# Three graph-convolution passes: psi two steps behind phi, the destination operand loaded feature-major, and gathered x rows stored once and reloaded

**Profiler page.** How to read it: one execution, slowest core, us unless ns; L and a number is a source line. 1 busy time by engine, 2 the same in 40 slices (tenths; PEclk the granted TensorE clock), 3 DMA queues, 4 the chain that set the end, 5 groups by cost and what they waited for, 6 DMA issues and landing times. The chain is left out here.

```text
span 9729.1 us, 137581 instructions
## 1 busy us (share of the span) xinstructions
PE 7399.8 (76%) x26703; PEld 4228.8 (43%) x26703; DVE 6304.2 (65%) x17950; ACT 4439.5 (46%) x9220; POOL 6230.4 (64%) x6994
## 2 busy tenths in 40 slices
PE   4565659999899998999899999996876667753332
PEld 3554544444344444444466666663333334431111
DVE  5777762222233334555589999997888889975554
ACT  3666653333333333555534444446773337752222
POOL 5777777777644345777555555547756556657777
PEclk7666669999999999999977667668996669985555
DMA  3333333333333333444422222216875559973332
GB/s 84 95 96 101 100 94 99 100 100 101 93 107 104 105 107 103 133 131 131 119 63 59 59 60 60 60 48 179 212 196 135 135 143 250 252 196 102 100 103 82
DMA packets 1741800, 1118.01 MB, mean 115 GB/s; under 512 B 311023, under 2 KB 1635564, under 8 KB 1741676
## 3 DMA queue, kind: packets, MB, share of 16 engines
q1 hardware_dynamic: 1573596, 853.37, 31.9%
q0 software_dynamic: 163072, 261.99, 11.2%
q10 hardware_dynamic: 5008, 1.32, 0.1%
HBM read 737.93 MB, written 387.86 MB: 116 GB/s over the span
## 5 line engine op out<-in xcount | busy, mean ns | idle before, releaser
L1215 DVE TENSOR_TENSOR_SCAN conv_total<-conv_mask,conv_total,bank 128x512 f32<-128x512 bf16 x291 | 372.3, 1279 | 1813.9 <-PE bank L1119 1099.1
L1408 PE MATMUL bank<-ident,gcn_summed 128*128 128x128 f32 (+1 forms) x1568 | 324.3, 344 | 1115.3 <-DVE gcn_summed L1558 1114.9
L1375 POOL DMA_INDIRECT gcn_src_rows<-t_x,gcn_at_src x784 | 810.9, 1034 | 238.4 <-issue 190.9
L1020 POOL DMA_INDIRECT conv_src_rows<-t_h,conv_at_src x784 | 747.8, 954 | 253.0 <-issue 196.2
L1508 ACT ACTIVATE gcn_y<-bank,gcn_b 64x512 f32<-64x512 f32 (+1 forms) x392 | 268.5, 685 | 1304.3 <-PE bank L1446 1304.3
L1408 PEld LDWEIGHTS bank<-ident,gcn_summed 128*128 128x128 f32 (+1 forms) x1568 | 202.4, 162 | 1426.0 <-issue 1176.2
L1164 ACT ACTIVATE conv_phi<-bank,phi_b 128x512 f32<-128x512 f32 x588 | 404.1, 687 | 787.9 <-PE bank L1106 787.9
L690 PE MATMUL bank<-wskip,node_x1T 128*128 128x128 f32 x784 | 305.2, 493 | 509.5 <-ACT node_x1T L720 509.5
L1090 PE MATMUL bank<-conv_mean,psi_w 128*128 128x512 f32 x1176 | 573.4, 610 | 103.8 <-DVE conv_mean L1220 103.0
L1105 PE MATMUL bank<-conv_srcT,w_src 128*128 128x512 f32 x1176 | 616.1, 606 | 19.9 <-issue 13.5
L1106 PE MATMUL bank<-conv_ownT,w_own 128*128 128x512 f32 x1176 | 602.8, 594 | 0.0
(11 more groups left out here) (321 smaller groups left out, 20981.1 us busy)
## 6 DMA issues: line engine op xcount, KB each, us to landing
conv_inv<-inv_count SPq DMA_DIRECT2D x294, 256.0 KB, 3.6
t_h<-node_h_rows SPq DMA_DIRECT2D x196, 256.0 KB
t_x<-node_x_rows SPq DMA_DIRECT2D x196, 256.0 KB
t_h<-conv_rows SPq DMA_DIRECT2D x196, 256.0 KB
conv_own_rows<-t_h SPq DMA_DIRECT2D x196, 256.0 KB, 3.8
gcn_own_rows<-t_x SPq DMA_DIRECT2D x196, 256.0 KB, 4.3
gcn_n_rows<-t_x SPq DMA_DIRECT2D x196, 256.0 KB
gcn_res_rows<-t_x SPq DMA_DIRECT2D x196, 256.0 KB, 3.5
```

The costliest lines, as they stand in the source:

```text
L1020: pool.indirect_dma_start(rows_[:, j * D:(j + 1) * D], None, table[:, :], bass.IndirectOffsetOnAxis(ap=index[:, j:j + 1], axis=0))\
L1375: pool.indirect_dma_start(src_rows[s][:, j * wide:(j + 1) * wide], None, table[:, :], bass.IndirectOffsetOnAxis(ap=at_src[u8][:, j:j + 1], ...
L1408: last = pe.transpose(b_agg[0:wide, j * P:(j + 1) * P], summed[s][:, j * wide:(j + 1) * wide], c.ident[:, :])
```

**Starting point.**

- time, median of 3 runs: 9731.73 us (9726.84 to 9748.63)
- the profiled execution: its time, its span: 9730.99 us, 9729.1 us
- PE busy: 7399.8 us (76%)
- DVE busy: 6304.2 us (65%)
- POOL busy: 6230.4 us (64%)
- ACT busy: 4439.5 us (46%)
- weights of phi's first layer in use (L1105): pass 0, pass 1, pass 2: about 1440 to 2650, to 3770, to 4850 us
- granted TensorE clock in the steady part of the three passes: 1.00
- share of the 16 DMA engines: pass 0, 1, 2: 0.37 to 0.40, 0.37 to 0.40, 0.48 to 0.51

**Task.**

```python
# 50,000 sorted-by-destination edge rows plus padding = 98 groups of 512 in the kernel
def mlp(h, w1, b1, w2, b2):
    return relu(h @ w1 + b1) @ w2 + b2

def conv(h, l):                                   # D = 128 features, hidden 256
    x_i, x_j = h[dst], h[src]
    m = mlp(concatenate([x_i, x_j - x_i], axis=1), phi_w1[l], phi_b1[l], phi_w2[l], phi_b2[l])
    agg = segment_sum(m, dst, num_segments=n) / deg
    return mlp(agg, psi_w1[l], psi_b1[l], psi_w2[l], psi_b2[l])

pr = x @ proj_w + proj_b
h = relu(conv(x, 0)) + pr
h = relu(conv(h, 1)) + h
x = layernorm(x + conv(h, 2))                     # L0, the three passes of this change
x = layernorm(x + attention(x, src, dst))         # L1
x = layernorm(x + two_weighted_gcn(x, ...))       # L2
x = layernorm(x + two_gcn(x, ...))                # L3
```

**Change tried.** The destination operand (x_i) of passes 1 and 2 is no longer loaded as rows and turned. Each of passes 0 and 1 also stores its result feature-major (`h1T`, `h2T`, 128 partitions by all columns), and the next pass loads 512 columns of it; as the rows that belong to no destination are no longer zeroed (the product with `place_mask` is gone), VectorE first clears them by the mask (`masked`) before the scan that spreads each destination's value. Pass 0 stores the x[dst] rows that it gathered into a table `xd`, and pass 2 loads them from there by plain DMAs in place of its second gather. psi of a group runs two steps after phi, in place of one, and its result is turned three steps after; the copy from PSUM to `rows` moves from VectorE to ScalarE. `ownT` and `hT` have four slots in place of two.

```diff
--- before.py
+++ after.py
+        t.h1T, t.h2T = (dram(f"t_{n}", [P, ROWS]) for n in ("h1T", "h2T"))
+        t.xd = dram("t_xd", [GROUPS * P, GROUP])
...
-        conv_pass(nc, a, c, e, r, t, bank, 0, a["x"], a["x"], e.src, False, t.h1, e.is_end)
+        conv_pass(nc, a, c, e, r, t, bank, 0, a["x"], None, e.src, False, t.h1, t.h1T)
         edge_scalars(nc, a, c, e, r, bank)
-        conv_pass(nc, a, c, e, r, t, bank, 1, t.h1, t.h1, e.src_at_end, True, t.h2, e.is_start)
-        conv_pass(nc, a, c, e, r, t, bank, 2, t.h2, t.h2, e.src_at_start, False, t.x1, e.is_end)
+        conv_pass(nc, a, c, e, r, t, bank, 1, t.h1, t.h1T, e.src_at_end, True, t.h2, t.h2T)
+        conv_pass(nc, a, c, e, r, t, bank, 2, t.h2, t.h2T, e.src_at_start, False, t.x1, None)
...
-def conv_pass(nc, a, c, e, r, t, bank, l, src_table, own_table, src_rows_at, backward, out_table, place_mask):
+def columns_of(table, g):
+
+    return table[:, bass.ds(g * GROUP, GROUP)]
+
+
+def partition_runs(table, g):
+
+    return table[bass.ds(g * P, P), :]
...
-                            wait_alone(sp, S["passed"], S["turned"], g - 3)
-                            sp.dma_start(tiles(own_rows[s][:, :]), group_rows(own_table, 0, at(g))).then_inc(S["own_in"][s], 16)
+                            wait_alone(sp, S["passed"], S["own_masked"], g - 3)
+                            sp.dma_start(own_rows[s][:, :], columns_of(own_columns, at(g))).then_inc(S["own_in"][s], 16)
...
+                    g = live(i, 1)
+                    if g is not None and first_layer:
+                        s = (u - 1) % 4
+                        sp.wait_ge(S["own_in"][s], landed(g, s, 4, 16 * TILES))
+                        sp.dma_start(partition_runs(t.xd, g), own_rows[s][:, :]).then_inc(S["x_out"][s], 16)
+                    g = live(i, 2)
+                    if g is not None and last_layer:
+                        s = (u - 2) % 4
+                        wait_alone(sp, S["passed"], S["residual"], g - 3)
+                        sp.dma_start(x_rows[s][:, :], partition_runs(t.xd, g)).then_inc(S["x_in"][s], 16)
                     g = live(i, 6)
-                    if g is not None:
+                    if g is not None and not last_layer:
                         s = (u - 6) % 4
+                        wait_alone(sp, S["passed"], S["h"], g + 1)
+                        sp.dma_start(columns_of(out_columns, at(g)), hT[s][:, :]).then_inc(S["columns_out"][s], 16)
+                    g = live(i, 9 if last_layer else 7)
+                    if g is not None:
+                        s = (u - 9 if last_layer else u - 7) % 4
                         wait_alone(sp, S["passed"], S["rows"], g + 1)
                         sp.dma_start(group_rows(out_table, 0, at(g)), tiles(rows[s][:, :])).then_inc(S["stored"][s], 16)
...
+                            pool.wait_ge(S["x_out"][s], landed(g - 4, s, 4, 16))
...
-                    g = live(i, 2)
-                    if g is not None and last_layer:
-                        s, s8 = (u - 2) % 4, (u8 - 2) % 8
-                        if isinstance(g, int) and g == 0:
-                            stage_own(0, s8)
-                        wait_alone(pool, S["passed"], S["residual"], g - 3)
-                        if not isinstance(g, int) or g + 1 < GROUPS:
-                            stage_own(g + 1, (s8 + 1) % 8)
-                        wait_alone(pool, S["passed"], S["own_staged"], g + 1)
-                        gather(x_rows[s], at_own[s8], a["x"], S["x_in"], s)
...
                         pe.wait_ge(S["gathered"][u], landed(g, u, 4, 16 * TILES))
-                        pe.wait_ge(S["own_in"][u], landed(g, u, 4, 16 * TILES if first_layer else 16))
-                        wait_from(pe, S["own_done"], g)
                         wait_from(pe, S["src_done"], g)
-                        transpose_tiles(pe, b_src, src_rows[u], c)
-                        transpose_tiles(pe, b_own, own_rows[u], c).then_inc(S["turned"], 1)
-                    g = live(i, 1)
-                    if g is not None:
-                        s = (u - 1) % 2
+                        if first_layer:
+                            pe.wait_ge(S["own_in"][u], landed(g, u, 4, 16 * TILES))
+                            wait_from(pe, S["own_done"], g)
+                            transpose_tiles(pe, b_own, own_rows[u], c)
+                        transpose_tiles(pe, b_src, src_rows[u], c).then_inc(S["turned"], 1)
+                    g = live(i, 2)
+                    if g is not None:
+                        s = u % 2
...
-                    g = live(i, 2)
-                    if g is not None:
-                        s = u % 2
+                    g = live(i, 3)
+                    if g is not None:
                         pe.wait_ge(S["conv_act"] if last_layer else S["h"], g + 1)
                         wait_from(pe, S["residual"] if last_layer else S["rows"], g)
-                        transpose_tiles(pe, b_rows, convT[s] if last_layer else hT[s], c).then_inc(S["h_turned"], 1)
+                        transpose_tiles(pe, b_rows, convT[(u - 3) % 2] if last_layer else hT[(u - 3) % 4], c)\
+                            .then_inc(S["h_turned"], 1)
...
                         for h in range(HALVES):
-                            wait_from(pe, S["phi_act"], HALVES * g)
+                            wait_from(pe, S["phi_act"], HALVES * (g - 1) + h + 1)
                             pe.matmul(b_phi[h][:, :], c.w_src[l][:, h * P:(h + 1) * P], srcT[s][:, :], start=True, stop=False)
-                            pe.matmul(b_phi[h][:, :], c.w_own[l][:, h * P:(h + 1) * P], ownT[s][:, :],
+                            pe.matmul(b_phi[h][:, :], c.w_own[l][:, h * P:(h + 1) * P], ownT[u][:, :],
                                       start=False, stop=True).then_inc(S["phi_hid"], 1)
-                    g = live(i, 1)
-                    if g is not None:
-                        s = (u - 1) % 2
-                        pe.wait_ge(S["psi_act"], HALVES * g + HALVES)
-                        pe.matmul(b_conv[:, :], c.psi_w2[l][:, 0, :], psi[s][0][:, :], start=True, stop=False)
-                    g = live(i, 0)
-                    if g is not None:
-                        s = u % 2
-                        pe.wait_ge(S["phi_act"], HALVES * g + HALVES)
+                    g = live(i, 2)
+                    if g is not None:
+                        s = u % 2
+                        for h in range(HALVES):
+                            pe.wait_ge(S["psi_act"], HALVES * g + HALVES)
+                            last = pe.matmul(b_conv[:, :], c.psi_w2[l][:, h, :], psi[s][h][:, :],
+                                             start=(h == 0), stop=(h == HALVES - 1))
+                        if first_layer:
+                            last = pe.matmul(b_proj[:, :], c.proj_w[:, :], ownT[(u - 2) % 4][:, :], start=True, stop=True)
+                        last.then_inc(S["conv"], 1)
+                    g = live(i, 0)
+                    if g is not None:
+                        s = u % 2
                         wait_from(pe, S["summed"], g)
                         for h in range(HALVES):
+                            pe.wait_ge(S["phi_act"], HALVES * g + h + 1)
                             last = pe.matmul(b_msg[:, :], c.phi_w2[l][:, h, :], phi[s][h][:, :],
                                              start=(h == 0), stop=(h == HALVES - 1))
                         last.then_inc(S["msg"], 1)
...
-                    g = live(i, 1)
-                    if g is not None:
-
-                        s = (u - 1) % 2
-                        last = pe.matmul(b_conv[:, :], c.psi_w2[l][:, 1, :], psi[s][1][:, :], start=False, stop=True)
-                        if first_layer:
-                            last = pe.matmul(b_proj[:, :], c.proj_w[:, :], ownT[s][:, :], start=True, stop=True)
-                        last.then_inc(S["conv"], 1)
...
-                            wait_from(act, S["conv"], g - 1)
-                            act.copy(ownT[s][:, :], b_own[:, :]).then_inc(S["own_done"], 1)
-                    g = live(i, 1)
-                    if g is not None:
-                        s = (u - 1) % 2
+                            wait_from(act, S["conv"], g - 3)
+                            act.copy(ownT[u][:, :], b_own[:, :]).then_inc(S["own_done"], 1)
+                    g = live(i, 2)
+                    if g is not None:
+                        s = u % 2
                         wait_from(act, S["conv"], g - 1)
...
+                    g = live(i, 3)
+                    if g is not None and not last_layer:
+                        s = (u - 3) % 4
+                        act.wait_ge(S["h_turned"], g + 1)
+                        if not isinstance(g, int) or g >= 4:
+                            act.wait_ge(S["stored"][s], landed(g - 4, s, 4, 16))
+                        act.copy(rows[s][:, :], b_rows[:, :]).then_inc(S["rows"], 1)
...
-                    g = live(i, 1)
```

(138 more changed lines are left out.)

16 lines of the change are left out of this document (4 added, 12 removed).

**Forecast.** The prediction took TensorE to bound passes 1 and 2 at about 9.75 us a group and POOL's gathers to bound pass 0: 9732 - 147 - 118 + 15 = 9482 us, 8 in 10 between 9430 and 9570.

**Outcome.** The edit saved 3.4% of the run time.

The changed kernel takes 9402.65 us (median of 4 runs, 9400.76 to 9406.63) against 9733.73 us for the kernel before (median of 4 runs): ratio 0.9658, 95% interval 0.9642 to 0.9675.

The account below looks back on a forecast made before the run.

Parts of the forecast that it names:

- TensorE's wait for conv_mean goes: Passes 1 and 2: the lags make mean ready a step early, removing waits of 0.56 and 0.5 us a group.
- the wrong floor: Passes 1 and 2: TensorE's period was put at about 9.75 us a group after the change.
- Pass 1 was to take 9.75 us a group and gain 147 us: Pass 1: from 11.25 to about 9.75 us a group, 1.5 us x 98 = 147 us.
- 0.3 of remaining steps: Pass 1, TensorE: 0.3 us a group kept for steps, beside 8.6 of matmuls and 0.87 of eight transposes.
- The four own transposes: Pass 1: taking them off TensorE removes 0.44 us a group; pass 2 loses its own transposes too.
- Pass 2 was to come to the same 9.75 us and gain 118 us: Pass 2: from 10.96 to about 9.75 us a group, 1.2 x 98 = 118 us.
- POOL's eight gathers stood near the old period: Pass 2: eight gathers at 1.25 us each held POOL near 10.96 us a group; the change removes four.
- Pass 0 was to gain nothing: Pass 0: POOL's nine gathers a group, 9 x 1.25 us plus four copies, stay, so no gain.
- The prediction's way to a slower kernel: Pass 0: POOL's copies stretch, +2 us a group, and extra stores delay loads; about 9860 us, slower 0.04.
- Longer tails and added stores: Three to five steps after the last group, plus the added stores, cost about 15 us.

**Why the prediction was right in its direction and short in its size.**

The main cause of the gain is that psi runs two steps behind phi: with psi one step behind again, in the old order of psi's second layer, the kernel took 9766.6 us in place of 9402.7. The prediction, 9482 us, had the mechanism in passes 1 and 2 (TensorE's wait for conv_mean goes, and the own transposes with it) and the wrong floor under it: it left 0.3 us of gaps a group where none stayed.

Before, TensorE and VectorE formed a loop: psi's first layer could not start until VectorE had summed the messages that TensorE had just finished. The timeline of the kernel before in pass 1 shows it:

```profile
3412.62 0.30 PEld L1119 LDWEIGHTS bank<-conv_phi,phi_w 128*128 128x128 f32 x2 [0.75 <-ACT conv_phi L1164]
3412.62 1.98 PE L1119 MATMUL bank<-conv_phi,phi_w 128*128 128x512 f32 x4
...
3414.44 1.02 PE L1126 MATMUL bank<-conv_psi,psi_w 128*128 128x512 f32 x2
...
3414.70 1.28 DVE L1215 TENSOR_TENSOR_SCAN conv_total<-conv_mask,conv_total,bank 128x512 f32<-128x512 bf16 x1 [6.79 <-issue]
...
3415.74 0.60 PE L545 MATMUL bank<-ident,conv_own_rows 128*128 128x128 f32 x4
...
3416.07 0.69 DVE L1220 TENSOR_TENSOR conv_mean<-conv_total,conv_inv 128x512 f32<-128x512 f32 x1
...
3416.82 1.98 PE L1090 MATMUL bank<-conv_mean,psi_w 128*128 128x512 f32 x4 [0.48 <-DVE conv_mean L1220]
```

The matmul behind the four message records (L1119) starts at 3414.44, psi starts at 3416.82, 2.38 us later, and the own transposes ran inside that gap. With the lag of two the mean is a step old, and the loop is open: the changed kernel runs 9.46 us a group in pass 1 against 11.26. With the rest of the change but psi one step behind, in the old order, the kernel took 9766.6 us, 0.4% slower than before: columns and xd table alone are worth nothing, since what they take off TensorE only lengthens its wait for mean (from 0.48 to 0.56 us in the groups read, to 1.02). The lag alone, with rows and the second gather kept, was not run; with the lag and the table but the operand as rows, and VectorE's list in a fitting order, the kernel took 9562.8 us, so those two are worth some 170 us, and the columns with their list the other 160.

Point by point:

- Pass 1 was to take 9.75 us a group and gain 147 us. Direction and mechanism right, term too small: 9.46 us, 174.6 us. The step that failed is the term "0.3 of remaining steps" in the sum 8.6 + 0.87 + 0.3, the small gaps that I took to stay between kinds of work; it measured nothing. They were waits as well: the message matmuls started when ScalarE's second activation was done (a gap of 0.08 us), phi started 0.24 us after the own scan ended (the profile names no releaser there), and a group of four records that starts after a wait takes 1.98 us and not 1.88. I read that 0.1 us as its first weight load, which starts only with the wait's end (the PEld row at 3412.62) and not behind a running matmul; no run tried it apart. Once TensorE never waits, all of that goes. It is 0.29 us x 194 groups = 56 of the 79 us missed; tails that cost less than forecast (some 11 us) and pass 0 (10 us) are nearly all of the rest. In the section "Step-by-step: what each phase is for" of "TensorE: Matmul & The Clock Gate", the Trainium skill has TensorE pull weight loads ahead of matmuls in flight; the 1.88 and 1.98 us rows are in line with it, as a TensorE that stands still has no matmul to hide one behind.
- The four own transposes were to be worth 0.44 us a group. Right for the lagged kernel and only there: with four idle transposes added to it the kernel took 9487.8 us, 85.2 us more for 194 groups, 0.44 each. In the loop of the kernel before they lay in the wait and cost nothing.
- Pass 2 was to come to the same 9.75 us and gain 118 us. Same miss: 9.46 us, 147.7 us. That POOL's eight gathers stood near the old period was right and is needed: with the x rows gathered again, pass 2 ran 10.69 us a group and the kernel took 9518.6 us, 116 us more. So the three parts do not add. The lag opens the loop, the table keeps POOL from closing in behind it, the columns take the own scan and 0.44 us off TensorE: with the operand as rows and VectorE's list in a fitting order the kernel took 9562.8 us, 160 us more.
- Pass 0 was to gain nothing, as POOL issues nine gathers a group. Right but for 10.4 us. (Nine times 1.25 us and four copies make 12.1 us, over the 11.8 to 11.9 us a group: from 1600 to 2400 us a gather with its pause took 1.235 us on average.) POOL's work is the same; one of its four copies got shorter. The groups of POOL by line, 1600 to 2400 us (busy us, mean ns), before and then changed:

```profile
L1016 POOL COPY e_fetched<-conv_place 128x4 f32 x68 | 19.7, 290 | 0.2
```

```profile
L1047 POOL COPY e_fetched<-conv_place 128x4 f32 x68 | 13.3, 196 | 0.3
```

  0.094 us x 98 = 9.2 us. The prediction's way to a slower kernel was that such copies would be stretched under VectorE's moved work; the one copy that moved got shorter. It goes with the lag: with psi one step behind again that copy took 280 ns, and pass 0 took 1143.5 us between the same records, 7.3 of the 10.4 us back. Which operation of the other engines it meets was not tried.
- Longer tails and added stores were to cost 15 us. Too much: 4.4 us in all between and behind the passes. The DMA share rose from 0.38 to 0.50 in pass 1 without a wait of TensorE in its steady part.

Why 9.46 us is the floor of this order of work: ten 512-column matmuls leave twenty records at 0.43 us, 8.6 us, and eight transposes 0.87 us. In the section "TensorE Precision Notes" of "FP8 and Floating Point Precision" the Trainium skill gives true FP32 four passes through the array; an estimate from it, four passes of 512 columns at 2.4 GHz, is 0.853 us a matmul, and two records at 0.43 us agree. To get lower, matmuls or transposes must go.

**What to carry to other kernels.**

Before pricing work that is taken off an engine, ask whether it lies in the engine's loop or in its wait: follow one period from the wait's end back to itself and sum only what is in between. When a lag opens that loop, forecast the engine at its bare work and take the small gaps off too, as here they all went with the waits; then look for the next engine just under the old period (here POOL at 10.7 us). And an in-order list couples what data does not: an operation that waits for this step's result, put ahead of older work, cost 492 us here, a part of it through the lower clock that came with the longer waits.

**What the runs showed of the hardware.**

- A wait costs TensorE 0.1 us more than its length: four 512-column records take 1.98 us after a wait and 1.88 us without one. In the rows after a wait the first weight load begins with the matmul and not before it.
- In pass 2 of the run with the rows in the unfitting order, TensorE stood still 1.7 us before phi and 1.1 us before the turn in each group. The granted clock there was 0.88 to 0.92 on average, between the full 2.4 GHz and the lower level of 1.2 GHz, and two records right after the wait before phi took 2.07 us, where after a wait at 1.00 they take 1.12. Part of the 14.34 us is thus the clock and not the wait: phi's eight records took 5.19 and 6.25 us in two groups against 3.43 in the changed kernel, an estimate of 1.7 to 2.7 us a group from these rows. In pass 1 of the same run, with one wait of about 1.0 to 1.3 us a group, and with psi one step behind, with one of 1.0 us in pass 1, the clock stayed at 1.00; so it did in the changed kernel from 2700 to 3560 and from 3600 to 4500 us, where TensorE never waited.
- A copy of 128x4 on POOL took between 0.18 and 0.68 us in these kernels: the one that stages the source rows took 0.18 us in pass 0 of the kernel before, 0.68 in pass 1. What beside it makes the difference was not tried; where POOL is the limit, as in pass 0, its length is on the path.
